# Attention and feed-forward block on one core: VectorE's shifts placed ahead of its sums, weight loads on ScalarE's queue, GpSimd's bias in mid-iteration

### What is the reference?

```python
h = _layernorm(x, axis=-1) * (1 + ca) + sa
x = x + ga * _L0_attn_ref(h, Wq, bq, Wk, bk, Wv, bv, Wo, bo)
h = _layernorm(x, axis=-1) * (1 + cb) + sb
x = x + gb * _L0_ffn_ref(h, w1, b1, w2, b2)

# in the attention, for the windows:
aw = jnp.einsum('bwqhd,bwkhd->bwhqk', qw, kw) * scale
ap = jax.nn.softmax(aw, axis=-1)
ctx = jnp.einsum('bwhqk,bwkhd->bwqhd', ap, vw)

# in the feed-forward:
h = jax.nn.gelu(jnp.einsum('bsd,hd->bsh', x, bw1) + b1, approximate=False)
out = jnp.einsum('bsh,dh->bsd', h, bw2) + b2
```

### What does the change do?

VectorE's `shift_scores(b, m + 1)` is issued ahead of `invert_sums(b, m)` in each iteration and in the first pair of the last batch. The sum over |w1| (`mean_w1`) moves from iteration 5 to iteration 6. The negated mean is taken by a product with a tile of -1 in place of a product with a constant. The five loads of the feed-forward's weights move from SyncE's queue (after other loads of iteration 0) to ScalarE's queue, in three parts behind the exponentials of slots 1, 2 and 3 of iteration 0. GpSimd's `add_win_bias` moves from the start of the next iteration to the middle of its own, behind `gate_biases`; `gate_out` waits for `h_lo_ready` in its place.

```diff
                 if prev:
+                    shift_scores(b, 1)
                     invert_sums(b, 0)
-                    shift_scores(b, 1)
                     take_context(b - 1, 1 - par, 1)
                 take_turn(b, par)
                 if after:
                     statistics(b + 2, 0)
-                if isinstance(b, int) and b == last - 2:
+                if isinstance(b, int) and b == last - 1:
                     mean_w1()
                 if prev:
                     gate_out(b - 1, 1 - par, 0)
+                shift_scores(b, 2)
                 invert_sums(b, 1)
-                shift_scores(b, 2)
                 take_mix(b)
                 if not after:
                     first_unit_statistics()
+                shift_scores(b, 3)
                 invert_sums(b, 2)
-                shift_scores(b, 3)
                 take_context(b, par, 0)
...
             def last_batch():
                 global_shift(last)
                 shift_scores(last, 0)
+                shift_scores(last, 1)
                 invert_sums(last, 0)
-                shift_scores(last, 1)
...
-                    nc.vector.tensor_scalar_mul(neg_mean[:], mean_var[:, 0:4, 0], -1.0)
+                    nc.vector.tensor_tensor(neg_mean[:], mean_var[:, 0:4, 0], neg_one[:], ALU.mult)
...
-                dve.wait_ge(win_biased, b + 1)
+                if isinstance(b, int) and b == last - 1:
+                    dve.wait_ge(first.h_lo_ready, 1)
+                else:
+                    dve.wait_ge(h_lo_ready, 2 * b + 5)
...
+            def load_ffn_weights(slot):
+                act.wait_ge(gates_full, 1)
+                for dst, src in (
+                    ((w2t_raw, w2t.rearrange("(c p) n -> p c n", p=P)),),
+                    ((w1_raw, w1.rearrange("(c p) n -> p c n", p=P)),),
+                    ((w1t_raw, w1t.rearrange("(c p) n -> p c n", p=P)), (ffn.bias1, b1),
+                     (ffn.bias2, b2.rearrange("(a n) -> a n", a=1).broadcast_to([P, E]))),
+                )[slot - 1]:
+                    act.dma_start(dst, src).then_inc(w_loaded, 16)
...
             def iteration(b, par):
-                if known_from(b, 1):
-                    add_win_bias(b - 1, 1 - par)
                 low_h(b + 1, 0)
                 low_h(b + 1, 1)
...
                 gate_biases(b, par)
+                add_win_bias(b, par)
                 add_rest(b)
```

More of the change, by code:

```diff
@@ L178, in adaln_block @@
         neg_half = sb("neg_half", [P, 4])
+        neg_one = sb("neg_one", [P, 4])
         x_pair = sb("x_pair", [P, 8, E])
@@ L460, in store_rest @@
                     sp.dma_start(dram, tile).then_inc(x1_stored, 16)
[L462 to L472, removed]
             def load_first_units():
@@ L518, in iteration @@
                     load_x_ln(b + 3, 0)
-                if isinstance(b, int) and b == 0:
-                    load_ffn_weights()
                 if isinstance(b, int) and b == last:
@@ L1158, in take_last_inverse @@
                 nc.scalar.copy(inv_t[:], turned[1][:]).then_inc(last_inv_taken, 1)
+            def load_ffn_weights(slot):
[7 more added lines that the diff above has]
+                    act.dma_start(dst, src).then_inc(w_loaded, 16)
             def iteration(b, par):
-                prev = known_from(b, 1)
+                prev, load = known_from(b, 1), isinstance(b, int) and b == 0
                 if prev:
@@ L1179, in iteration @@
                 exponentials(b, 1)
+                if load:
+                    load_ffn_weights(1)
                 modulate(b + 1, 1 - par, 1, 0)
@@ L1186, in iteration @@
                 exponentials(b, 2)
+                if load:
+                    load_ffn_weights(2)
                 take_queries(b + 1, 0)
@@ L1194, in iteration @@
                 exponentials(b, 3)
+                if load:
+                    load_ffn_weights(3)
                 if known_below(b, NB - 2):
@@ L1563, in first_unit_statistics @@
                 dve.wait_ge(dve_step, step())
-                nc.vector.tensor_scalar_mul(neg_mean[:], first.mean_var[:, :, 0], -1.0)
+                nc.vector.tensor_tensor(neg_mean[:], first.mean_var[:, :, 0], neg_one[:], ALU.mult)
                 nc.vector.tensor_scalar_add(first.var_eps, first.mean_var[:, :, 1], EPS).then_inc(first.stats_ready, 1)
@@ L1752, in _ @@
             nc.vector.memset(ones[:], 1.0)
+            nc.vector.memset(neg_one[:], -1.0)
             nc.vector.memset(bias_heads[:], 0.0)
@@ L1910, in last_batch @@
             def last_batch():
-                add_win_bias(last - 1, 1 - last_par)
                 low_first_unit(0)
```

### What does the profiler show before the change?

The page is one execution under the profiler, slowest core; times in us unless marked ns, Lnnn a source line. Parts: engine busy times, 40 slices in busy tenths (PEclk is TensorE's granted clock), DMA queues, the critical chain, the costliest instruction groups (busy, mean ns, idle before and its releaser), DMA issues.

```text
span 546.8 us, 14098 instructions
## 1 busy us (share of the span) xinstructions
PE 511.2 (93%) x5104; PEld 433.7 (79%) x5104; DVE 439.9 (80%) x1051; ACT 375.7 (69%) x596; POOL 289.8 (53%) x268
## 2 busy tenths in 40 slices
PE   3697999899999997999899999999999999999997
PEld 3575777778777786878687789898999999989996
DVE  5678798969889898978795988787888888878762
ACT  1448587857868696888569676676677666766750
POOL 3105252664554455473447776666667666666643
PEclk9999899989999999999799999999999999999999
DMA  8733095543517071261602421221222122212112
GB/s 217 163 80 91 2 288 158 131 113 86 155 26 212 3 205 38 79 165 31 155 2 78 136 71 55 89 75 61 86 86 86 52 73 86 77 59 88 40 40 78
DMA packets 52199, 52.15 MB, mean 95 GB/s; under 512 B 3608, under 2 KB 51376, under 8 KB 52152
## 3 DMA queue, kind: packets, MB, share of 16 engines
q1 hardware_dynamic: 50344, 50.58, 32.8%
q10 hardware_dynamic: 1808, 0.95, 0.8%
HBM read 34.72 MB, written 16.79 MB: 94 GB/s over the span
## 4 chain that ended last, share of the span: by engine, by line
PE 65%; DVE 15%; issue 7%; ACT 4%; POOL 4%; DMA 3%; SPq 1%; DVEq 0%; POOLq 0%; ACTq 0%
PE bank L957 18%; PE bank L985 18%; PE bank L693 4%; PE bank L643 4%; DVE row_max L1314 3%; PE bank L583 3%; DVE row_sum L1329 3%; PE bank L584 3%; PE bank L585 3%; PE bank L657 3%; PE bank L936 2%; DVE prob L1320 2%; PE bank L706 2%; DMA w_q<-in_wq 1%; PE bank L674 1%
## 5 line engine op out<-in xcount | busy, mean ns | idle before, releaser
L985 PE MATMUL bank<-signs,act_hi 128*128 128x256 f32 x512 | 120.7, 278 | 0.7 <-DVE act_lo L1696 0.4
L1245 ACT ACTIVATE bank<-bank,ffn_small 128x512 f32<-128x512 f32 x128 | 95.4, 754 | 37.0 <-PE bank L957 37.0
L985 PE MATMUL bank<-signs,act_lo 128*128 128x256 f32 x512 | 120.3, 278 | 0.0
L1696 DVE TENSOR_TENSOR act_lo<-bank,act_hi 128x512 fp32r<-128x512 f32 x128 | 86.8, 689 | 26.4 <-ACT bank L1245 24.3
L985 PEld LDWEIGHTS bank<-signs,act_hi 128*128 128x128 f32 x512 | 96.3, 188 | 3.9 <-DVE act_lo L1696 1.3
L985 PEld LDWEIGHTS bank<-signs,act_lo 128*128 128x128 f32 x512 | 96.2, 188 | 2.5
L1243 ACT ACTIVATE act_hi<-bank,ffn_small 128x512 fp32r<-128x512 f32 x68 | 53.3, 784 | 34.2 <-PE bank L957 34.2
L1966 POOL TENSOR_TENSOR y<-y,y_tmp 128x256 f32<-128x256 f32 x64 | 47.4, 741 | 30.9 <-DVE y_tmp L1715 30.5
L1694 DVE CAST act_hi<-bank 128x512 fp32r<-128x512 f32 x60 | 41.0, 683 | 21.1 <-ACT bank L1245 21.1
L957 PE MATMUL bank<-h_hi,signs 128*128 128x512 f32 x128 | 52.6, 411 | 0.0
L1953 POOL TENSOR_TENSOR y<-x_pair,out_bias 128x1024 f32<-128x1024 f32 x16 | 38.4, 2402 | 25.5 <-DMA out<-y 25.4
(11 more groups left out here) (195 smaller groups left out, 1252.5 us busy)
## 6 DMA issues: line engine op xcount, KB each, us to landing
x_pair<-x_between SPq DMA_DIRECT2D x16, 512.0 KB, 3.9
out<-y SPq DMA_DIRECT2D x15, 512.0 KB, 3.0
x_pair<-in_x SPq DMA_DIRECT2D x24, 256.0 KB, 4.1
x_win<-in_x SPq DMA_DIRECT2D x16, 256.0 KB, 4.2
x_between<-x_win SPq DMA_DIRECT2D x16, 256.0 KB
x_rest<-in_x SPq DMA_DIRECT2D x8, 256.0 KB
x_between<-x_rest SPq DMA_DIRECT2D x8, 256.0 KB
f_gate_now<-gates_between SPq DMA_DIRECT2D x16, 128.0 KB, 3.7
```

The lines of the kernel that those rows point to most:

```text
L985: done = nc.tensor.matmul(result[t % 2][:, 0:E], a[par][:, f, t * P:(t + 1) * P], w2_sign[:, f, :], start=f == 0 and a is act_hi, stop=f = ...
L1245: nc.scalar.activation(bank, bank, ACT.Gelu, scale=alpha1[:, f:f + 1], bias=bias1[:, f:f + 1]).then_inc(gelu_done, 1)
L1696: nc.vector.tensor_tensor(act_lo[par][:, f, :], bank, act_hi[par][:, f, :].bitcast(F32), ALU.subtract).then_inc(act_lo_ready, 1)
```

### How long did it take before?

| what | before |
|---|---|
| time, median of 3 runs | 548.04 us (547.79 to 548.41) |
| the profiled execution: its time, its span | 548.6 us, 546.8 us |
| PE busy over the span | 511.2 us (93%) |
| DVE busy over the span | 439.9 us (80%) |
| ACT busy, POOL busy over the span | 375.7 us (69%), 289.8 us (53%) |
| chain that ended last: share of PE, of DVE | 65%, 15% |
| PE's score products (L643): idle before them, ended by DVE prob | 9.0 us |
| from 133 to 164 us: PE busy, DVE busy | 29.95 us, 27.53 us |
| from 100 to 133 us: PE busy, DVE busy | 30.50 us, 27.60 us |
| from 194 to 227 us: PE busy, DVE busy | 29.69 us, 29.72 us |

### Did it help?

New time over old: 1.0221, so slower.

The changed kernel takes 559.85 us (median of 4 runs, 555.56 to 563.23) against 547.91 us before (median of 4, 545.84 to 548.41): ratio 1.0221, 95% interval 1.0125 to 1.0317. It is slower by some 12 us, and its runs fall into two pairs, 555.6 and 556.5 us at a mean granted clock of 0.985, 563.2 and 563.2 us at 0.976. The profiled execution is one of the second pair (563.23 us, span 561.4 us; before 548.6 us, span 546.8 us).

The account below looks back on a forecast made before the run. TensorE sets the pace (busy 29.95 of 31.00 us). Later transposes +8.6 us, less 2.0, 2.3 and 0.8, plus 0 to 1 for loads, gave +3.5 to +4.5; +3.5 taken: 551.5 us, range 546.5 to 555.

Parts of the forecast that it names:

- the chain: VectorE's shift, then sums and reciprocal, GpSimd's spread, TensorE's transposes: scores of slot 3 start 1.0 us later than before.
- the waits for the shift: TensorE's score products wait 9.0 us for VectorE's shifts in the whole run, all the reordering can win back.
- the stall of the negated mean: VectorE's 0.97 us negation was to stall no longer, bringing VectorE to the shift of slot 2 about 0.7 us earlier.
- TensorE's clock: TensorE's granted clock behind the new gaps: the forecast sum had no term for it.
- The delay of the transposes: Iterations 1 to 5 lose 1.0 us each, iterations 0 and 6 about 1.8 each: +8.6 us.
- everything else: Iteration 2's normalisation -2.0 us, the w1 sum -2.3, the last batch some 0.8 gained, loads 0 to +1.
- The last batch: The last batch was to gain some 0.8 us from its earlier shift on VectorE.
- Iteration 2, whose normalisation had taken 4.12 us: Normalisation beside GpSimd's bias took 4.12 us against 2.1 elsewhere; 2.0 us was to be given back.
- iteration 5, which the sum over |w1| left: The 2.21 us sum over w1 leaves the crowded iteration 5: 2.3 us was to be given back.
- The loads on ScalarE's queue: The matrices' loads were to cost between 0 and +1 us by their issues on ScalarE.
- The way to the other side: VectorE early enough that TensorE finds the spread inverse ready; both score waits vanish, 541 us; faster had chance 0.18.

### Why was the prediction right in its path and wrong in its size?

**The main cause.** Putting VectorE's shift of slot 2 ahead of its sums of slot 1 makes the spread inverse late, and TensorE, whose order has the transposes of that inverse ahead of the scores of slot 3, waits for it 16.2 us in iterations 0 to 6 (0.6 us before). With this one exchange undone in the changed kernel, the time fell from 559.85 to 540.26 us; with it alone put into the kernel before, the time rose from 546.85 to 564.07 us.

**Right:** the direction, the place and the chain. The prediction followed shift, sums, spread and transposes, and found that TensorE has no gap behind the scores of slot 3 to absorb a delay. It also said that the waits for the shift, 9.0 us, are all that can be won back; in the changed kernel they are gone.

**Wrong, the first step: the stall of the negated mean.** In the kernel before, VectorE's negation of the mean took 0.97 us in a common iteration. The prediction took it that as a product of two tiles it "no longer stalls", so that VectorE would come to the shift of slot 2 0.7 us earlier and the scores of slot 3 would start only 1.0 us late. The negation as a product of two tiles took 0.97 us again (153.35 to 154.32 in iteration 3), beside GpSimd's subtraction, whose two instructions ended at 154.30. VectorE gained nothing: it began the shift 18.53 us after the scores of slot 0 (136.38 to 154.91), and the kernel before had begun the sums 18.53 us after them (126.08 to 144.61). In the kernel before the same was seen with the product by a constant: GpSimd's subtraction ended at 144.00 and the negation at 144.03. In that kernel's iteration 2, where GpSimd's subtraction was over at 110.64, the negation at 111.59 took 0.17 us.

```profile
108.03 2.61 POOL L1845 TENSOR_TENSOR h_lo<-h_full,h_hi 128x512 fp32r<-128x512 f32 x2 [4.20 <-ACT h_full L1065]
...
111.59 0.17 DVE L1354 TENSOR_SCALAR neg_mean<-mean_var 128x4 f32<-128x4 f32 x1
...
141.38 2.62 POOL L1845 TENSOR_TENSOR h_lo<-h_full,h_hi 128x512 fp32r<-128x512 f32 x2 [6.53 <-ACT h_full L1065]
```

The long negation and the subtraction go together whichever form is used. The Trainium skill, SBUF — State Buffer, section "SBUF: two separate sides", says that a VectorE operation with two SBUF inputs contends for the port pair it shares with a GpSimd operation that reads SBUF, and that whichever starts first holds the pair for the whole instruction while the other blocks; the 0.97 us here agree.

So the price was not 1.0 us in a common iteration but 1.8 us (32.04 against 30.26 us at full clock): 2.23 us of new wait and 0.41 us of a wait for ScalarE, less 0.54 and 0.50 us of waits for the shift, come to 1.6 us of it. The prediction also counted iteration 2 among those that lose 1.0 us because a wait and a stall go, but in the kernel before it had neither (the scores of slot 3 at 118.31 us had no wait, and the negation took 0.17 us).

**Wrong, the missing term: TensorE's clock.** The sum had none. The gap of 2.0 to 3.2 us ahead of the transposes was followed in iterations 0, 1, 2, 4 and 5 by a stretch at the lower level of 1.2 GHz. Iterations 4 and 5 took 33.6 and 33.5 us in place of 32.0 us, and iteration 2 took 35.0 us. In the profiled execution TensorE was busy 7.5 us longer for the same products. With TensorE kept busy through the gap by eight products whose result is not used, the path unchanged, the kernel took 553.7 us in place of 559.85 us, and the four of iterations 1 to 6 in which the clock had fallen took 9.1 us less in all. The Trainium skill, TensorE: Matmul & The Clock Gate, section "What's actually happening", names the same two levels and ties them to how busy the engine has been; the windows of this case agree (1.00 before the gap of iteration 2, 0.50 behind it). Why the clock fell after some gaps of 2.23 us and held after others of equal length is not settled by these runs.

**The sum, term by term.** The delay of the transposes was put at 8.6 us and came to about 13 us (553.70 us with the gap filled less 540.26 us with the one exchange undone); the clock was put at nothing and came to 6.2 us by the medians; everything else was to give back 4.1 to 5.1 us and gave back 6.6 us (540.26 us against 546.85 us for the kernel before).

**Terms that were small or mis-sized.** The last batch was to gain 0.8 us from VectorE's shift of its slot 1 being placed early. From the scores of slot 3 in iteration 6 to those of the last batch the time went from 31.76 to 27.78 us: a gain of 4.0 us. Before, TensorE had waited 1.44 us for that shift, and the clock was 0.72 in the stretch from 260 to 270 us that follows; after, both are gone; no run made this early shift alone. Iteration 2, whose normalisation had taken 4.12 us beside GpSimd's bias, gained 2.9 us where 2.0 were forecast, and iteration 5, which the sum over |w1| left, gained 1.6 us where 2.3 were (both read from slot 3 to slot 3, the kernel before against the changed kernel with the one exchange undone: 33.20 against 30.27 us, 32.60 against 30.99 us). The loads on ScalarE's queue showed no price: no wait of TensorE in iteration 0 names them, and they are still in the kernel that took 540.26 us; they were not put back alone.

**The way to the other side** that the prediction named was a time of 541 us, if VectorE came so early that the spread inverse stayed ready for TensorE. It did not, as VectorE came no earlier. The changed kernel with the sums of slot 1 put back ahead of the shift of slot 2 had the spread inverse ready in all iterations but 0 and 5 (waits of 0.64 and 0.28 us) and took 540.26 us; that the two times are close is luck, as it does not save 1 us in each iteration: its common iteration is still 30.27 us, since the window product then waits 0.42 us for ScalarE and the scores of slot 3 wait 0.59 us for the shift. The gain comes from iterations 2 and 5 and the last batch.

### What carries over to other kernels?

When one piece of work is moved ahead of another on an engine, follow what is pushed back as well as what is pulled forward: here 2.6 us of shift went in front of a 1.4 us sum whose consumer stood earlier in TensorE's program order than the consumer of the shift. If a producer must become later, put the work that is ready ahead of its consumer: moving 1.1 us of score products in front of the transposes took 16 us off. And price a new gap on TensorE by more than its length, since the products behind it may run at the lower clock: behind gaps of some 2 us an iteration took 1.5 us longer in two iterations and 2.9 and 3.1 us in two others.

### What was not expected?

The granted clock fell after gaps of 2.23 us in some iterations and held at 1.00 after nearly equal ones in others of the same execution (2.23 us in iteration 3, 2.18 us in iteration 6). Runs of the same kernel differ by 7.7 us (555.56 to 563.23 us, at mean clocks of 0.985 and 0.976); a clock that falls behind more of the gaps in some runs would explain that, but no run of the faster pair has a trace to show it. Useless work paid: 56 added products, overwritten at once, made the kernel 6.2 us faster by the medians. And a product of two 128x4 tiles, 0.16 us by itself, took 0.97 us beside a GpSimd subtraction, just as the product with a constant had done.
